# Written-out steps, moved GpSimd additions, tiled small products and joined tails in a one-layer language-model tower

**Trace summary.** One profiled execution on the slowest core, in us unless ns is written; L12 is line 12 of the kernel. 1 busy time (PEld: TensorE's weight loads), 2 busy tenths in 40 slices (PEclk: granted clock), 3 DMA queues, 4 the chain that ended last, 5 costly groups with the idle time before them and its releaser, 6 DMA issues.

```text
span 1089.3 us, 23251 instructions
## 1 busy us (share of the span) xinstructions
PE 980.1 (90%) x8128; PEld 899.0 (83%) x8128; DVE 852.1 (78%) x1804; ACT 565.6 (52%) x1015; POOL 585.3 (54%) x439
## 2 busy tenths in 40 slices
PE   1869999998999999999753899999999999999994
PEld 0657887877888888887653899999999999999993
DVE  4767879888787988876553788888888888888881
ACT  3435454544545454452423566666666666666651
POOL 6254656464665646534413156655556655556654
PEclk9989999999999999999876899999999999999998
DMA  8773110111101010001102465566766566666642
GB/s 254 181 162 90 31 58 12 56 44 41 59 20 61 8 55 29 20 16 59 51 20 77 174 201 173 176 176 180 201 198 174 174 176 182 201 199 175 178 103 34
DMA packets 51944, 122.04 MB, mean 112 GB/s; under 512 B 9725, under 2 KB 36108, under 8 KB 43681
## 3 DMA queue, kind: packets, MB, share of 16 engines
q1 hardware_dynamic: 32193, 101.26, 29.1%
q0 software_dynamic: 19680, 19.82, 9.5%
HBM read 90.65 MB, written 33.36 MB: 114 GB/s over the span
## 4 chain that ended last, share of the span: by engine, by line
PE 74%; DVE 10%; issue 6%; POOL 4%; ACT 3%; DMA 2%; POOLq 0%; SPq 0%; DVEq 0%; ACTq 0%
PE bank L1141 69%; DVE sm L884 2%; PE bank L1408 2%; DVE pl L981 2%; PE bank L1399 2%; POOL out L516 1%; ACT xnh L555 1%; DVE kT L971 1%; DMA out<-yw,meta 1%; PE bank L1289 1%; POOL small L473 1%; PE bank L1382 1%; DVE small L995 1%; PE bank L1307 1%; DVE hf L991 1%
## 5 line engine op out<-in xcount | busy, mean ns | idle before, releaser
L745 ACT ACTIVATE he<-bank,B 128x308 f32<-128x308 f32 x256 | 132.7, 519 | 170.8 <-PE bank L1141 164.9
L502 POOL TENSOR_TENSOR W2l<-W,W2h 128x1024 fp32r<-128x1024 f32 x32 | 100.9, 3154 | 183.7 <-ACT W2h L726 183.7
L1119 DVE CAST heh<-he 128x308 fp32r<-128x308 f32 x256 | 139.5, 545 | 58.9 <-ACT he L745 58.8
L516 POOL DMA_INDIRECT out<-yw,meta x96 | 158.6, 1652 | 34.7 <-issue 30.0
L1141 PE MATMUL bank<-xeh,W1h 128*128 128x308 f32 x512 | 163.7, 320 | 7.9 <-issue 6.7
L1141 PE MATMUL bank<-xel,W1h 128*128 128x308 f32 x512 | 156.9, 306 | 0.0
L1141 PE MATMUL bank<-heh,W2h 128*128 128x308 f32 x512 | 156.1, 305 | 0.7 <-DVE yT L1106 0.7
L1141 PE MATMUL bank<-xeh,W1l 128*128 128x308 f32 x512 | 156.2, 305 | 0.0
L1141 PE MATMUL bank<-hel,W2h 128*128 128x308 f32 x512 | 156.1, 305 | 0.0
L1141 PE MATMUL bank<-heh,W2l 128*128 128x308 f32 x512 | 155.6, 304 | 0.0
L1121 DVE TENSOR_TENSOR hel<-he,heh 128x308 fp32r<-128x308 f32 x256 | 122.7, 479 | 8.8
(11 more groups left out here) (193 smaller groups left out, 2435.4 us busy)
## 6 DMA issues: line engine op xcount, KB each, us to landing
W<-w SPq DMA_DIRECT2D x64, 1024.0 KB, 7.1
xe<-pl SPq DMA_DIRECT2D x1, 10062.0 KB
xr<-xe SPq DMA_DIRECT2D x32, 314.4 KB
pe_tab<-positions SPq DMA_DIRECT2D x8, 512.0 KB, 4.5
out<-hf SPq DMA_DIRECT2D x8, 512.0 KB, 3.2
out<-yw,meta POOLq DMA_INDIRECT x96
Win<-w_in SPq DMA_DIRECT2D x1, 1364.0 KB
xe<-pl,slot POOLq DMA_INDIRECT x64
```

Of the source, the lines that this page charges most:

```text
L502: pool.tensor_tensor(W2l[b][:, t, :], W2[:, t, :], W2h[b][:, t, :].bitcast(f32), ALU.subtract).then_inc(w2l_also, 1)
L516: pool.indirect_dma_start(out, bass.IndirectOffsetOnAxis(ap=meta[b][0:SR[j], j, 0:1].bitcast(i32), axis=0), yw[b][0:SR[j], j, :], None, co ...
L745: act.activation(he[:, m % 2, :], bank[m % 4][:, 0:C], ACT.Gelu, bias=B1_col(e, m)).then_inc(h1_taken, 1)
L1119: dve.tensor_copy(heh[b][:, m, :], he[:, m % 2, :]).then_inc(heh_set, 1)
```

**Timings so far.**

| what | value |
|---|---|
| time, median of 3 | 1092.32 us (1091.21 to 1092.75) |
| the profiled execution: its time, its span | 1091.25 us, 1089.3 us |
| TensorE matmul busy | 980.1 us (90%) |
| VectorE busy | 852.1 us (78%) |
| GpSimd busy | 585.3 us (54%) |
| ScalarE busy | 565.6 us (52%) |
| chain that ended last, by engine | TensorE 74%, VectorE 10%, issue 6%, GpSimd 4%, ScalarE 3% |
| 90 to 500 us: TensorE idle, from the busy time by window | 13 us |

**Computes.**

```
h = emb_table[x] + positions                        # [4, 1024, 256]
# block, on layernorm(h)
xn = ln(x) ; q, k, v, gate = xn @ wq, wk, wv, silu(xn @ wg)      # 16 heads of 16
ret = (q k^T * decay, causal) @ v ; gn = per-head norm of ret
x = x + (gate * gn) @ wo + bo
u, g = split(ln(x) @ w_in + b_in) ; x = x + silu(u) * g @ w_out + b_out   # 682 hidden
h = h + x
# experts, on xt = layernorm(h)
logits = xt @ gate_w + gate_b ; top 2 of 32, weights from their softmax, capacity 308
h = h + weighted sum of gelu(xt_e @ w1 + b1) @ w2 + b2
```

**Change tried.** It writes all steps out; moves two additions of 128x1024 on GpSimd (the bias into `a` until the first query product has been taken from its bank, the sum into `hf` until the routing weights are set); cuts the key-value and state products into blocks of 32 rows or columns, so that the state is 64 wide instead of 256; computes the logits with the gate weights as the stationary side, in four column blocks, with a copy on ScalarE and one transpose in the next step; joins the two 42-wide tails of the first feed-forward product into one, and the low part of the tail into spare rows of its high part in the second; and puts matmuls into `bank` 0 and 5 whose results nobody reads.

```diff
-    same = (p[:, None] // HD == p[None, :] // HD)
+    same = (p[:, None] % (2 * HD) // HD == p[None, 0:2 * HD] // HD)
...
-            with eng.Fori(0, (G - 4) // 2) as i:
-                for r in range(2):
-                    step(i * 2 + (2 + r), r, True, True, True, i + 1)
-            step(G - 2, 0, True, True, True, G // 2 - 1)
+            for s in range(2, G - 1):
+                step(s, s % 2, True, True, True, s // 2)
...
-                    wait_apart(pool, osum_set, p)
+                    wait_apart(pool, wt_set, p)
...
+                root_3(1)
                 if ahead:
-                    wait_apart(pool, xnl_set, KD * (s + 2))
+                    wait_apart(pool, qk_taken, 4 * (s + 1) + 1)
                     a_plus_bo(s + 1, 1 - par)
-                root_3(1)
                 if first:
...
+            for x in (Wtailh, Wtaill):
+                act.activation(x[:, :, :], const[:, 0:D].rearrange("p (k n) -> p k n", k=KD), ACT.Copy, scale=0.0).then_inc(wtail_set, 1)
...
+                    wait(act, lgT_full, s)
+                    act.activation(lgT[:, :], bank[4][:, 0:P], ACT.Copy).then_inc(lgT_taken, 1)
...
-                    wait(dve, g_full, NH * p + j + 1)
+                    wait(dve, g_full, (NH - 1) * p + min(j + 1, NH - 1))
                     wait(dve, u_taken, NH * p + j + 1)
+                    if j == NH - 1:
+                        t = slice(64, 64 + TW)
+                        dve.wait_ge(in_tail, 16)
+                        dve.scalar_tensor_tensor(su[0:TW, j % 2, :], bank[5][t, :], vtail[t, V_BGL + j:V_BGL + j + 1],
+                                                 su[0:TW, j % 2, :], ALU.add, ALU.mult).then_inc(prod_set, 1)
+                        return
...
                     wait(dve, prodh_set, NH * p + j + 1)
-                    dve.tensor_tensor(prodl[0:w, j, :], su[0:w, j % 2, :], prodh[0:w, j, :].bitcast(f32),
+                    low = prodh[64:64 + TW, j, :] if j == NH - 1 else prodl[:, j, :]
+                    dve.tensor_tensor(low, su[0:w, j % 2, :], prodh[0:w, j, :].bitcast(f32),
...
-                        dve.tensor_tensor(state[:, :], bank[7][:, 0:D], bd_tab, ALU.mult).then_inc(state_set, 1)
-                        return
-                    dve.tensor_tensor(stmp[:, :], bank[7][:, 0:D], state[:, :], ALU.add).then_inc(kv_added, 1)
+                        dve.tensor_tensor(state[:, :], bank[7][:, 0:KD * 2 * HD], bd_tab, ALU.mult).then_inc(state_set, 1)
+                        return
+                    dve.tensor_tensor(stmp[:, :], bank[7][:, 0:KD * 2 * HD], state[:, :], ALU.add).then_inc(kv_added, 1)
 
                     dve.wait_ge(kv_added, seq * 7 + (4 * par + c))
                     dve.tensor_tensor(state[:, :], stmp[:, :], bd_tab, ALU.mult).then_inc(state_set, 1)
...
+                if not second:
+                    join_tails()
...
                     wait(dve, lg_full, s)
-                    dve.tensor_tensor(lgs[:, :, :], bank[4][:, 0:J * E].rearrange("p (j e) -> p j e", j=J),
...
+            def keep_busy(b, n):
+
+                for _ in range(n):
+                    pe.matmul(bank[b][:, :], ident, const[:, 0:GT], start=True, stop=True)
...
+            def logits(s):
+
+                wait(pe, lgT_taken, s)
+                pe.transpose(bank[4][:, P:2 * P], lgT[:, :], ident).then_inc(lg_full, 1)
...
                     wait(pe, u_taken, NH * p + j)
+                    if j == NH - 1:
+                        pe.wait_ge(wtail_set, 6)
+                        wait(pe, prod_set, NH * p + j)
+                        for k in range(KD):
+                            last = split_product(bank[5][:, :], k, (Wtailh[:, k, :], Wtaill[:, k, :]), (x2h[:, k, :], x2l[:, k, :]))
+                        last.then_inc(u_full, 1)
+                        return
                     in_product(bank[4], j * P, w).then_inc(u_full, 1)
                     wait(pe, prod_set, NH * p + j)
                     in_product(bank[5], HID + j * P, w).then_inc(g_full, 1)
...
+                def kv(c):
+                    for m in range(KD):
+                        for r in range(4):
+                            f0 = m * P + 32 * r
+                            last = mm(bank[7][32 * r:32 * r + 32, m * 2 * HD:(m + 1) * 2 * HD], ktok[:, c, f0:f0 + 32],
+                                      own_columns(c, 4 * m + r, 1), True, True)
+                    return last
+
                 def chunk(c):
                     t = slice(c * P, (c + 1) * P)
                     empty_state = par == 0 and c == 0
...
                             to_tokens(c - 1)
+                    if c == 0:
+                        last = kv(c)
+                    if not empty_state:
                         for m in range(KD):
-                            mm(bank[6][:, m * P:(m + 1) * P], state[:, m * P:(m + 1) * P], qT[:, m, t], m == 0, False, True)
-
-                    for m in range(KD):
-                        last = mm(bank[7][:, m * P:(m + 1) * P], ktok[:, c, m * P:(m + 1) * P], own_columns(c, 4 * m, 4),
-                                  True, True)
+                            for r in range(4):
+                                q_ = slice(32 * r, 32 * r + 32)
+                                after = mm(bank[6][q_, m * P:(m + 1) * P], state[q_, m * 2 * HD:(m + 1) * 2 * HD], qT[q_, m, t],
+                                           m == 0, False, True)
+                        if c == 0:
+                            last = after
+                    if c > 0:
+                        last = kv(c)
                     last.then_inc(kv_full, 1)
                     wait(pe, sc_masked, 16 * s + 4 * c + 4)
                     for n in range(4):
...
+                            if c == 0:
+                                wait(pe, gate_taken, KD)
+                            keep_busy(5, 1)
...
                     for m in range(KD):
+                        if m == 1 and (not isinstance(s, int) or s > 1):
+                            logits(p)
...
+                    if not first:
+                        keep_busy(0, 3)
...
+                    if not second:
+                        keep_busy(5, 3)
...
-                        j, w = 2 * i + jj, HW[n]
-                        if n == NH - 1:
-                            pe.wait_ge(ones_row_set, 1)
-                            w = BROW + 1
+                        j = 2 * i + jj
                         if j == 0:
                             wait(pe, prodl_set, NH * p + n + 1)
                         t = slice(j * P, (j + 1) * P)
-                        for m, (x, y) in enumerate(((prodh[0:w, n, t], Wouth[0:w, n, :]), (prodh[0:w, n, t], Woutl[0:w, n, :]),
-                                                    (prodl[0:w, n, t], Wouth[0:w, n, :]))):
+                        pairs = ((prodh[:, n, t], Wouth[:, n, :]), (prodh[:, n, t], Woutl[:, n, :]), (prodl[:, n, t], Wouth[:, n, :]))
+                        if n == NH - 1:
+                            pe.wait_ge(ones_row_set, 1)
+                            pe.wait_ge(brow_set, 3)
+                            pairs = (pairs[0], pairs[1])
+                        for m, (x, y) in enumerate(pairs):
                             last = mm(bank[4 + i][:, jj * D:(jj + 1) * D], x, y, jj == 0 and n == 0 and m == 0,
-                                      jj == 1 and n == NH - 1 and m == 2, True)
+                                      jj == 1 and n == NH - 1 and m == 1, True)
                     last.then_inc(o_full, 1)
                 ffn_out(0)
                 if ahead:
                     xT(s + 1)
+                    if not second:
+                        keep_busy(5, 2)
                 ffn_out(1)
+                if not first:
+                    keep_busy(0, 3)
...
                     queries(s + 1)
+                elif first:
+                    keep_busy(0, 2)
...
                     wait(pe, xtT_taken, KD * s)
-                    for j in range(J):
-                        for k in range(KD):
-                            last = mm(bank[4][:, j * E:(j + 1) * E], xtT[:, k, j * P:(j + 1) * P], Gw[:, k, :], k == 0, k == KD - 1)
-                    last.then_inc(lg_full, 1)
+                    for k in range(KD):
+                        for j in range(J):
+                            last = mm(bank[4][E * j:E * (j + 1), 0:P], Gw[:, k, :], xtT[:, k, j * P:(j + 1) * P],
+                                      k == 0, k == KD - 1, True)
+                    last.then_inc(lgT_full, 1)
+                    if not ahead:
+                        logits(s)
+                if not ahead:
+                    keep_busy(0, 3)
             steps(pe, step)
             count(G + 1)
+            keep_busy(0, 17)
```

More of the change, by code:

```diff
@@ L33 @@
 EPS = 1e-5
-BROW = 64
+TW = HID - (NH - 1) * P
+BROW = P - 2
 NN = J
@@ L47 @@
 K_BD = K_K + KD * P
-K_CAUSAL = K_BD + KD * P
+K_CAUSAL = K_BD + KD * 2 * HD
 K_ID = K_CAUSAL + P
@@ L97, in build @@
         vec = sb("vec", [P, V_ALL])
```

(61 more changed lines are left out.)

**After the run.** The edit saved 2.9% of the run time.

The changed kernel takes 1060.32 us (median of 4 runs, 1060.22 to 1060.42) against 1092.53 us for the kernel before on the same chip (median of 4, 1091.21 to 1093.23): a ratio of 0.9707, 95% interval 0.969 to 0.9723. That is 32.2 us, or 2.9%, faster.

A forecast was written before the change was run, and what follows sets the result against it. TensorE was taken to set the steps' time, idling 13 of 410 us. Gains of 2.6 us a step (18 over seven), 3 for the loop and 5 for the clock, less 1 or 2 preparation, made 25: 1067 us, range 1056 to 1079.

The forecast's parts named there:

- the bias addition: Each step: moving it more than halves VectorE's 2.88 us normalised rows, ends the output product's 1.37 us wait; 1.0 us stays.
- the chunk products: Smaller state and its tiled products in each step: zero gain, less work for VectorE but more instructions for TensorE.
- the logits alone: Logits in each step: 1.97 us on TensorE falls to 0.8, keys then wait for the residual, 0.7 us stays.
- The joined tails: Feed-forward tails in each step: six of twelve products go, 1.4 us; 0.9 counted with the silu wait and low tail's savings.
- their preparation: Preparing the joined tail weights: costs 1 or 2 us.
- The loop: Loop's single return: 1.89 us idle plus some 1.4 us of keys at about half rate, 3 us gained in all.
- The unread matmuls: Thin steps at the end and ahead of the experts: unread matmuls hold the clock and should bring 5 us.
- The way to a slower kernel: Unread matmuls outlast first expert rows' arrival, 32-wide pieces cost more than joined tails return: near 1101 us; slower 0.04.

**Why the prediction was right, and where a step of it was not.**

I forecast 1067 us with a range of 1056 to 1079, from a gain of 25 us; measured were 1060.32 us and a gain of 32.2. The direction and the range held. The sum was too small, and mainly because two of its steps missed: the bias addition and the chunk products.

- **The main cause** is that in the six middle steps (from the key transposes of step 1 to those of step 7) TensorE has less to execute and no longer waits for the input of the output product. These steps take 352.10 us instead of 378.38, which is 26.3 of the 32 us; TensorE is busy 21.9 us less in them and idles 4.4 us less. Put back in the changed kernel, the two GpSimd additions cost these steps 10.5 us, the small products in their whole form 8.05, the loop 7.7 and the separate tails 4.9.
- **The largest single part** is the GpSimd addition of the bias. With it alone put back the six steps take 361.35 us instead of 352.10 and the kernel 1070.64 us (ratio to before 0.9815 instead of 0.9707). Beside it VectorE's two normalised rows take 2.80 us instead of 0.72, and TensorE waits 1.3 us a step for the gated product behind them.
- **The step that failed there:** I counted 1.0 us a step and wrote that part returns, "since the addition now stands just ahead of the residual that needs it". It does not: the addition is for the next group, whose residual comes a whole step later. In the trace after, the residual starts at 372.32 us in the middle of the addition (371.46 to 373.81) and takes 0.69 us, as it does elsewhere. Nothing returns, and the part is worth 1.5 us a step (9.25 over six).
- Why the place matters: beside the bias addition in its old place a pair of VectorE's normalised rows took 2.80 us instead of 0.72, and beside the sum into hf a copy of four columns took 2.25 us instead of 0.17. In its new place the bias addition runs beside operations that keep their usual times: the residual, which reads a TensorE bank (0.69 us), and the statistics of two rows of `a`, which read on-chip memory (SBUF) alone (0.75 us, at 373.04). The Trainium skill, "SBUF — State Buffer", section "Who interferes with whom", says that a VectorE instruction in a mode that takes both read ports, or with two inputs in SBUF, contends with GpSimd, and that in such a mode whichever of the two issues first blocks the other for the whole instruction. These rows agree: the copy was issued 0.15 us after the sum and ended with it (331.74 and 331.72 us). The traces do not show which mode an operation takes. I had seen the collision, but not that its new place had only operations that do not collide.
- **The sum into hf**, the other moved addition, was not in my forecast, and its own worth is not shown. With both additions put back the six steps take 362.64 us, with the bias addition alone 361.35, but the times overlap (ratios 0.9813 to 0.9874 and 0.9798 to 0.9831). Its move spares 2.8 us of TensorE's waits for the routing counts, and 3.2 us of waits for the masked scores come in their place; in every other step GpSimd's gathers and scatters behind the sum hold these scores.
- **The second step that failed:** the tiled chunk products, which I put at zero. With logits, key-value and state products whole again the six steps take 8.05 us more, 1.34 a step where I had 0.7 for the logits alone. The key-value product holds TensorE 0.15 us per chunk instead of 0.54; the state product went the other way, 0.57 instead of 0.45. I counted instructions, and not that each key-value block streams 32 columns instead of 128 and that eight such blocks together are over in 0.15 us.
- **The joined tails** came out nearly as forecast in the steps, 0.81 us against 0.9, since the output product now waits 0.55 us for the last silu. For their preparation I had 1 or 2 us, and in step 0 it lies on the chain for 1.7. With the tails apart the start was 2.6 us shorter, but that run's granted clock between 40 and 50 us was also higher, 1.00 against 0.66.
- **The loop:** 3 us fits the trace of the kernel before, where the step across the return was 3.3 us longer than the like step two later (66.60 against 63.33 us). Put back in the changed kernel, the loop costs 7.7 us in the steps, 5.5 at the return and 1.0 in each of two others. Why it costs more there no run shows.
- **The unread matmuls:** 5 us forecast; without them the first expert product comes 6.6 us later, 4.6 in the last two steps and what follows them, and 2.1 in the start, which I had not counted and where the granted clock falls to 0.63 between 70 and 80 us. Of the part "ahead of the experts" little came: 0.4 us between the landing of the first expert's rows and that product, and from there on the experts take as long (502.6 against 502.3 us).
- The way to a slower kernel that I had named did not come (its 1101 us had no sum behind it). The seventeen unread matmuls did not run past the arrival of the first expert's rows: when these landed at 554.1 us, TensorE had been idle for 2.8 us. And the key-value and state pieces cost TensorE 0.72 us per chunk together, not more than the whole products (0.99).

**What to carry to other kernels.**

Where VectorE's operation takes three times its usual time, look at what GpSimd does in the same microseconds, and move that to a stretch whose VectorE operations keep their usual times beside it (here reads of TensorE's banks and row statistics); then ask which later reader needs the result, and in which step, before you charge anything back. A product of which only the diagonal blocks are needed was worth cutting here where the cut also shortened what streams through (key-value, over 3 times faster), and not where each piece still streamed all 128 columns (state, slower). A saving on TensorE that ends at a wait for another engine is worth only the part ahead of that wait.

**What the hardware showed that I had not expected.**

- A GpSimd addition of 128x1024 (2.4 us) held a VectorE copy of 128x4 for 2.25 us, so the length of the VectorE operation says nothing of what the collision costs; reads of TensorE's banks (0.69 us) and row statistics (0.75 us for two) beside such an addition were untouched.
- The loop's return left TensorE 1.9 us without work in the kernel before and 3.1 us in the changed one with the loop back, and the products behind it then came every 0.43 us instead of 0.23 for some seven products, in a window with a granted clock of 0.97 of full speed.
- One execution paused TensorE 4.7 us in step 0 with nothing in the profile that it waited for, and one of another kernel 2.7 us in two pieces; the changed kernel, with step 0 written out in the same words as the first of them, had no such pause there. What it is stays open.
